# Expert results added in turn into three arrays of sums instead of two

## What was changed

A third array is made. Block b is added to array b mod 3 and waits for block b - 3 in that array. `mix` clears the second and the third array, so 17 more DMA issues stand on GpSimd there. The wait of VectorE for a free `y` buffer still is for the add of block b - 4, now on one of three semaphores. In `finish` three arrays are loaded per tile: GpSimd adds the second to the first in place, then VectorE adds the third.

```diff
+SUMS = 3
@@ mix, GpSimd
-                            pool.dma_start(sums_scr[1][bass.ds(t * P, P), :], zeros[:]).then_inc(s["rows_cleared"], 16)
+                            for rows in sums_scr[1:]:
+                                pool.dma_start(rows[bass.ds(t * P, P), :], zeros[:]).then_inc(s["rows_cleared"], 16)
@@
-                pool.wait_ge(s["rows_cleared"], 16 * 2 * (NT + 1))
+                pool.wait_ge(s["rows_cleared"], 16 * SUMS * (NT + 1))
@@ experts, GpSimd
-                    wait(pool, added[b % 2], 16 * (b // 2))
-                    pool.indirect_dma_start(out=sums_scr[b % 2], out_offset=bass.IndirectOffsetOnAxis(ap=row_sum[:, b:b + 1], axis=0),
-                                            in_=y[b % DEEP][:], in_offset=None, compute_op=ALU.add).then_inc(added[b % 2], 16)
+                    wait(pool, added[b % SUMS], 16 * (b // SUMS))
+                    pool.indirect_dma_start(out=sums_scr[b % SUMS], out_offset=bass.IndirectOffsetOnAxis(ap=row_sum[:, b:b + 1], axis=0),
+                                            in_=y[b % DEEP][:], in_offset=None, compute_op=ALU.add).then_inc(added[b % SUMS], 16)
@@ experts, VectorE
-                        wait(dve, added[i], 16 * (DEEP // 2 * u + (r - 2) // 2 + 1 - DEEP // 2))
+                        b = s - 2 - DEEP
+                        if b >= 0:
+                            dve.wait_ge(added[b % SUMS], 16 * (b // SUMS + 1))
@@ finish, SyncE
-                    for part in range(2):
+                    for part in range(SUMS):
                         sp.dma_start(sums[part][i][:], sums_scr[part][bass.ds(t * P, P), :]).then_inc(sums_in[i], 16)
@@ finish, VectorE
-                    dve.wait_ge(sums_in[i], 32 * (u + 1))
-                    dve.tensor_tensor(total[:, bass.ds(t, 1), :].rearrange("p o d -> p (o d)"), sums[0][i][:], sums[1][i][:], ALU.add) \
+                    dve.wait_ge(pair_done, t + 1)
+                    dve.tensor_tensor(total[:, bass.ds(t, 1), :].rearrange("p o d -> p (o d)"), sums[0][i][:], sums[2][i][:], ALU.add) \
                         .then_inc(total_done, 1)
@@ finish, GpSimd (new)
+                def body(t, i, u):
+                    pool.wait_ge(sums_in[i], 16 * SUMS * (u + 1))
+                    pool.tensor_tensor(sums[0][i][:], sums[0][i][:], sums[1][i][:], ALU.add).then_inc(pair_done, 1)
```

More of the change, by code:

```diff
@@ L1507, in experts @@
         h_ps, y_ps = [ps(f"h_ps{i}") for i in range(2)], [ps(f"y_ps{i}") for i in range(2)]
-        added = [sem(f"e_added{i}") for i in range(2)]
+        added = [sem(f"e_added{i}") for i in range(SUMS)]
         x_turned, x_high, x_low, h_done, relu_done, square_done, h_turned, h_high, h_low, y_done, y_kept = (
@@ L1549, in _ @@
                                                 compute_op=ALU.bypass).then_inc(x_in[b % GATHERS], 16)
-                for i in range(2):
-                    pool.wait_ge(added[i], 16 * BLOCKS // 2)
+                for i in range(SUMS):
+                    pool.wait_ge(added[i], 16 * ((BLOCKS - i + SUMS - 1) // SUMS))
             @block.scalar
@@ L1671, in ring @@
             return [es.enter_context(nc.sbuf_tensor(f"o_{name}{i}", [P, DIM], F32)) for i in range(DEEP)]
-        sums, total = [ring("even"), ring("odd")], es.enter_context(nc.sbuf_tensor("o_total", [P, NT, DIM], F32))
-        total_done = sem("o_total_done")
+        sums, total = [ring("first"), ring("second"), ring("third")], es.enter_context(nc.sbuf_tensor("o_total", [P, NT, DIM], F32))
+        pair_done, total_done = sem("o_pair_done"), sem("o_total_done")
         sums_in, stored = [sem(f"o_sums_in{i}") for i in range(DEEP)], sem("o_stored")
@@ L1696, in body, with _ @@
                 def body(t, i, u):
-                    dve.wait_ge(sums_in[i], 32 * (u + 1))
-                    dve.tensor_tensor(total[:, bass.ds(t, 1), :].rearrange("p o d -> p (o d)"), sums[0][i][:], sums[1][i][:], ALU.add) \
+                    dve.wait_ge(pair_done, t + 1)
+                    dve.tensor_tensor(total[:, bass.ds(t, 1), :].rearrange("p o d -> p (o d)"), sums[0][i][:], sums[2][i][:], ALU.add) \
                         .then_inc(total_done, 1)
                 tiles(dve, body)
+            @block.gpsimd
+            def _(pool):
+                def body(t, i, u):
+                    pool.wait_ge(sums_in[i], 16 * SUMS * (u + 1))
+                    pool.tensor_tensor(sums[0][i][:], sums[0][i][:], sums[1][i][:], ALU.add).then_inc(pair_done, 1)
+                tiles(pool, body)
             @block.scalar
@@ L1759, in program @@
         xn_scr = nc.dram_tensor("xn_scr", [NT, P, ROW], F32, kind="Internal").ap()
-        sums_scr = [nc.dram_tensor(f"sums_scr{i}", [(NT + 1) * P, DIM], F32, kind="Internal").ap() for i in range(2)]
+        sums_scr = [nc.dram_tensor(f"sums_scr{i}", [(NT + 1) * P, DIM], F32, kind="Internal").ap() for i in range(SUMS)]
         mix(nc, sem, a_scr, x, L0_xattn_Wout, L0_xattn_bout, g_xattn, g_ffn, L0_ffn_Ws1, L0_ffn_Ws2, L0_ffn_Wr,
```

## The program it belongs to

```
gate = zeros((T, E)).at[arange(T)[:, None], idx].add(w)      # 6 of 32 entries per token
for w1, w2, g in experts:
    acc = acc + g[:, None] * (square(relu(xf @ w1.T)) @ w2.T)
out = x + tanh(g_ffn) * (shared + acc)
```

## Where the time went without the edit

| what | before |
|---|---|
| median of the runs | 1461.55 us |
| the profiled execution's own time | 1462.28 us |
| its span | 1460.6 us |
| `experts`: first add issued | 958.5 us |
| `experts`: last add issued | 1414.0 us |
| `finish`: first load issued | 1424.0 us |
| `finish`: last addition on VectorE begins | 1457.3 us |
| moved by DMA from 1420 us to the end | 12.59 MB |

### Profiler output for the unedited kernel

The page is one execution under the profiler, slowest core; times in us unless marked ns, Lnnn a source line. Parts: engine busy times, 40 slices in busy tenths (PEclk is TensorE's granted clock), DMA queues, the critical chain, the costliest instruction groups (busy, mean ns, idle before and its releaser), DMA issues. The chain is left out here.

```text
span 1460.6 us, 27153 instructions
## 1 busy us (share of the span) xinstructions
PE 1277.6 (87%) x7520; PEld 901.1 (62%) x7521; DVE 963.0 (66%) x1870; ACT 713.5 (49%) x1280; POOL 538.8 (37%) x460
## 2 busy tenths in 40 slices
PE   4998799999999999957999843599999999999960
PEld 4787344444444444425777633498888888988850
DVE  6875567777777777717665459866666666667633
ACT  3333177777777777742222201065555555555520
POOL 2333122212221212121121210257677777777740
PEclk9999589999999999978999966899999999999985
DMA  6778678878998999544333111199999999999969
GB/s 201 195 204 221 189 207 216 206 206 240 208 217 225 224 222 207 159 150 145 119 107 114 52 50 58 53 238 217 222 228 215 223 224 225 224 217 224 163 95 345
DMA packets 190989, 272.11 MB, mean 186 GB/s; under 512 B 39584, under 2 KB 107168, under 8 KB 186816
## 3 DMA queue, kind: packets, MB, share of 16 engines
q1 hardware_dynamic: 155936, 184.70, 45.6%
q0 software_dynamic: 32672, 82.33, 27.0%
q10 hardware_dynamic: 2304, 4.20, 0.7%
HBM read 160.79 MB, written 109.84 MB: 185 GB/s over the span
## 5 line engine op out<-in xcount | busy, mean ns | idle before, releaser
L673 DVE TENSOR_REDUCE a_tops<-a_top_ps 128x1 f32<-128x512 f32 x512 | 329.7, 686 | 127.8 <-PE a_top_ps L734 127.8
L627 ACT ACTIVATE a_probs<-a_logit_ps 128x1024 f32<-128x1024 f32 x256 | 257.6, 1024 | 70.0 <-PE a_logit_ps L744 68.7
L1543 POOL DMA_INDIRECT sums_scr<-e_y,row_sum x128 | 202.3, 1580 | 89.9 <-DMA sums_scr<-e_y,row_sum 39.6
L734 PE MATMUL a_top_ps<-k_op,q_op 48*128 48x512 f32 x512 | 187.2, 519 | 3.5 <-DVE a_tops L673 3.4
L597 POOL TENSOR_TENSOR a_less_hi<-a_minus,a_one 4x512 fp32r<-4x512 f32 x32 | 33.0, 1030 | 358.8 <-ACT a_minus L633 358.8
L1625 PE MATMUL e_h_ps<-w_hi,e_xT_lo 128*128 x512 | 150.1, 293 | 2.3 <-issue 1.0
L734 PEld LDWEIGHTS a_top_ps<-k_op,q_op 48*128 48x128 f32 x512 | 79.2, 190 | 117.8 <-DVE a_tops L673 79.4
L1547 POOL DMA_INDIRECT xg<-xn_scr,row_token x120 | 136.7, 1139 | 36.6 <-issue 29.9
L1627 PE MATMUL e_h_ps<-w_lo,e_xT_hi 128*128 x512 | 145.8, 285 | 0.0
L1626 PE MATMUL e_h_ps<-w_hi,e_xT_hi 128*128 x512 | 145.6, 284 | 0.0
L1564 ACT ACTIVATE e_relu<-e_h_ps 128x256 f32<-128x256 f32 x128 | 49.3, 385 | 194.0 <-PE e_h_ps L1627 194.0
(11 more groups left out here) (304 smaller groups left out, 2544.2 us busy)
## 6 DMA issues: line engine op xcount, KB each, us to landing
wt_scr<-a_w_turned SPq DMA_DIRECT2D x32, 1024.0 KB, 4.2
w_raw<-wt_scr SPq DMA_DIRECT2D x128, 256.0 KB, 5.2
w_raw<-in_L_ffn_W SPq DMA_DIRECT2D x32, 512.0 KB, 4.7
a_w_raw<-in_L_ffn_W SPq DMA_DIRECT2D x32, 512.0 KB, 4.9
q_op<-qT_scr SPq DMA_DIRECT2D x192, 64.0 KB, 4.4
k_op<-kT_scr SPq DMA_DIRECT2D x192, 64.0 KB, 4.6
sums_scr<-m_zeros POOLq DMA_DIRECT2D x18, 256.0 KB, 2.3
p_x<-in_x SPq DMA_DIRECT2D x4, 1024.0 KB, 11.1
```

The source lines that it names most:

```text
L627: act.activation(probs[s % 2][:, 2 * slot:2 * slot + 2, :].rearrange("p j q -> p (j q)"), logit_ps[slot][:], ACT.Exp, scale=1.0 / math.sqr ...
L673: dve.reduce_max(tops[i][:, head, c:c + 1], top_ps[odd][:], AX.X).then_inc(top_found, 1)
L734: pe.matmul(top_ps[odd][:], q_op[i][rows, pair, c * P:(c + 1) * P], k_op[i][rows, pair, :], start=True, stop=True).then_inc(top_scored, 1)
L1543: pool.indirect_dma_start(out=sums_scr[b % 2], out_offset=bass.IndirectOffsetOnAxis(ap=row_sum[:, b:b + 1], axis=0), in_=y[b % DEEP][:], i ...
```

## Timing with the edit

Run time stayed within half a per cent, up by 0.45%.

| what | before | after |
|---|---|---|
| median of the runs | 1464.40 us (13 runs, 1455.89 to 1468.41) | 1470.46 us (13 runs, 1465.16 to 1473.36) |
| ratio to before | | 1.0045, 95% interval 1.0028 to 1.0063 |
| the profiled execution's own time, its span | 1462.28, 1460.6 us | 1469.09, 1467.4 us |
| first scaled result of the experts begins | 957.5 us | 960.7 us |
| last scaled result begins | 1412.5 us | 1407.7 us |

The change makes the kernel slower, by 0.45%, some 6.6 us. The table splits the difference of the two spans, 6.8 us: the stages ahead of the experts end 3.2 us later, the experts (first to last scaled result) take 447.0 instead of 455.0 us, the drain after them 11.1 instead of 11.5, and the last stage, from its first load to the end, 48.6 instead of 36.6 us.

What follows compares the result with a forecast made beforehand. TensorE was taken to bound the experts and transfers the last stage. Sum: 1461.55 + 10.6 (loads) + 1.2 (last addition) + 0.4 (third issue) + 0.5 (clearing) - 1.0 (experts) = 1473.3 us, 0.8% slower, range 1468 to 1478.5.

Steps and rivals of the forecast that it cites:

- The last stage: End of the kernel, bound by transfers: 10.6 us for 4.19 MB more loads, 1.2 for the last addition, 0.4 for a third issue.
- The clearing in the mix stage: Mix stage: clearing the third array goes where transfers and GpSimd have room, given 0.5 us.
- The experts: Experts stage, TensorE the limit at 79.28 of 80 us busy: 1 us back, mostly at its end from earlier last adds.
- TensorE hardly waits: Experts: TensorE waits 2.2 us for want of issue in 440 us, never long for GpSimd or VectorE.
- the shortened waits are slack: Experts: waits a third array can shorten, GpSimd's 39.6 us and VectorE's 50.8 us, are slack.
- VectorE's 50.8 us: Experts: VectorE's wait for a free buffer of results, still that of four blocks back with a third array.
- The strongest way to the other side: Experts: three arrays let adds flow, removing TensorE's gaps and shortening the drain, some 15 us; faster by over 0.3%: chance 0.05.
- The two missed terms: Mix stage's clearing, given 0.5 us more, and the experts, given 1.0 us back.

## Afterwards

### Why the prediction was right about the time and wrong about the experts

The prediction said 1473.3 us, 0.8% slower, in a range from 1468 to 1478.5 us. The change measured 1470.46 us, 0.45% slower (ratio 1.0045, interval 1.0028 to 1.0063). The main cause is the last stage, which loads three arrays instead of two at the rate at which transfers already bound it: 36.6 us became 48.6. With the clearing and reading of a third array alone, and the adds going to two as before, the kernel took 1476.04 us, 13.2 us more than before (14.2 by the ratio, 1.0097).

- The last stage was forecast at 12.2 us more: 10.6 for 4.19 MB at 397 GB/s, 1.2 for GpSimd's last addition, 0.4 for a third issue. Its own trace shows 12.0 us and 403 GB/s. Before the change the last addition began 33.3 us after the first load; after it GpSimd's last addition began 43.9 us after the first load, 10.6 us more, and VectorE's followed 1.4 us behind it, of which 1.26 us are GpSimd's addition. The step held.
- The clearing in the mix stage was given 0.5 us. It was too small. From the first clearing to the first scaled result, six kernels that clear one array took 286.3 to 288.5 us and four that clear two took 288.7 to 291.0 us; the means are 287.7 and 289.8, so 2.1 us. Of these, 1.4 us are one instruction of GpSimd, the `DRAIN` that ends the stage after the clearings have landed: 2.84 us in all six, 4.23 us in all four. The prediction looked for room for the transfers and not at what stands behind them. Why the instruction takes longer after 17 more issues is open. The lines, before and after the change:

```profile
L865 POOLq DRAIN  x1: 2837/2837/2837, 868.1 to 868.1; - x1
```
```profile
L866 POOLq DRAIN  x1: 4226/4226/4226, 870.4 to 870.4; - x1
```

- The experts were given 1 us, with the sentence that TensorE hardly waits and that the shortened waits are slack. This step failed: the stage went from 455.0 to 447.0 us. VectorE's 50.8 us, read as a wait for a free buffer of results, were none: with a ring of eight results instead of four the line still stood at 51.2 us and the time did not change (ratio 0.9999). But TensorE did wait. The prediction looked at the row of its matmuls (2.2 us) and not at that of its weight loads, which had 17.9 us in 48 waits ahead of the first product.
- The cause of these waits, and of the gain, is where GpSimd issues the gather. With three arrays an add starts 0.3 us after its result and the gather behind it 3.1 us after the scaling began, clear of TensorE's register load for the first product; with two arrays the add waits, the gather drifts, and 82 of 122 of these loads met it and took 588 ns in the mean instead of 349 to 381. Issuing the gather ahead of the add in the three-array kernel put it on that load: TensorE's waits ahead of the first product went from 2.4 to 27.1 us, the stage from 447.0 to 454.6 us and the time to 1475.50 us. Taking that load away (the first product on a fixed tile, which is no longer the layer) and issuing the gather first gave 438.5 us in the stage with two arrays; without the load, three arrays in the usual order gave 438.4 us. So the third array adds nothing by itself.
- The gather's place acts in a second way, through the landing of its rows. With two arrays and without the first load, the usual order still took 455.9 us: its adds fell up to 5.1 us behind, the gathers stand behind them, and 14.7 us of TensorE's gaps came right after rows that landed late. Issuing the gather first removed them. In the kernel before, 11 gaps, 6.1 us, are of this kind, and 15.8 us of longer gaps stand ahead of the first product; after the change none of the first kind is left, 2.0 us of the second, and 6.3 us ahead of the second product. The sums of gaps shrink by more than the stage; against that, the weight loads within the first product stand 127 ns apart in the mean instead of 123, over 1364 of them.
- The strongest way to the other side was said to be that three arrays let adds flow past full DMA engines and win some 15 us. The size of the stage's reserve was about right (455.0 to 438.4 us), the mechanism was not: at two arrays and a DMA share of 0.99 the stage reached 438.5 us. The reserve is in TensorE's register loads and in gathers that stand behind late adds.

The two missed terms work against each other, +1.6 and -7.0 us, which is most of the distance between the 11.75 us forecast and the some 6.6 us measured. That the time still fell into the range is in part luck: the sum starts from a median of 1461.55 us, and over all 13 executions the same kernel took 1464.40. Counted from its own start the range begins 6.45 us up, and the measured difference stands just inside.

What is left open is why a register load is slow beside a gather's issue, and how the 8.0 us of the change divide between the faster register loads and the rows that land in time.

### What to carry to other kernels

A wait that is slack on its own engine can still decide where that engine's next instruction falls, and so what it disturbs: look at where the issues of GpSimd stand against the register loads of the engine that sets the pace, and not only at who waits for whom. A busy share of 99% on TensorE does not exclude nearly 4% of gaps; compare the count of matmuls in a stretch and read the waits of its weight loads too. Splitting sums over one more array costs its loads and its clearing in full, here 13 to 14 us, so look first for a reordering that gives the same gain for nothing; here swapping two issues alone was not it, since the register load stood in the new place (1461.51 us against 1462.11 before), but together with no first load it gave 1445.61 us. That kernel leaves out the expert's first matrix, so the figure only says what getting rid of that load could be worth; no kernel that computes the layer has reached it.

### What the runs showed of the hardware

A register load from memory on the chip takes 283 ns at the least on TensorE in the kernels before and after. For the first product it took 588 ns in the mean where it met a gather's issue before the change, and 647 ns with the gather ahead of the add; beside an add's issue the means were 287 to 381 ns. Not every meeting is slow: without the first load and with three arrays, 9 loads for the second product met a gather and took 313 ns in the mean. SyncE's own register loads show the same difference. With three arrays and no first load they all fell beside an add's issue:

```profile
L1242 SPq TENSOR_LOAD <-expert_at x27: 260/267/272, 960.9 to 1321.8; - x27
```

With two arrays, no first load and the gather first, they all fell beside a gather's issue:

```profile
L1240 SPq TENSOR_LOAD <-expert_at x26: 270/572/919, 971.5 to 1319.5; - x26
```

267 against 572 ns in the median, for the same instruction. The runs show that the two go together; they do not show what is shared between the engines. The Trainium skill, "DMA: Bandwidth & Descriptors", section "Latency and other measured facts", gives a floor of about 600 ns for a `tensor_load`; the loads measured here start at 260 to 283 ns, and here the measurement decides.

The gather's line on GpSimd lasts 1.0 us in the median before and after the change (1.5 us at most), while its rows land a median of 5.3 us (after) to 5.8 us (before) after the issue. The Trainium skill, "Perfetto Trace Analysis", section "DMA Instruction — SWDGE (GPSIMD)", says that the profiler's end of such an instruction is the end of the descriptors' generation and not of the movement; the trace agrees with that. The load on the DMA engines did not decide: from 1040 to 1360 us their share was 0.98 to 1.00 in the two shortest stages and 0.97 to 0.98 in the kernel before.
